# Shared and expert networks of a mixture-of-experts layer: 512 tokens a unit with features on partitions, in place of 128 tokens a unit with tokens on partitions

### What is the reference?

```python
def _ln(x, g, b):
    mu = jnp.mean(x, axis=-1, keepdims=True)
    var = jnp.mean(jnp.square(x - mu), axis=-1, keepdims=True)
    return (x - mu) * jax.lax.rsqrt(var + EPS) * g + b

x1 = jnp.einsum('btd,hd->bth', x, sw1) + sb1
x2 = jnp.einsum('btd,hd->bth', x, sw2) + sb2
sh = _ln(jax.nn.silu(x1) * x2, s_ln_g, s_ln_b)
shared_out = jnp.einsum('bth,dh->btd', sh, sw3) + sb3
x_moe = x[index_b, index_t]
...
weights = jax.nn.softmax(jnp.concatenate([shared_scores, top1_score], axis=-1), axis=-1)
shared_w, expert_w = (weights[:, 0], weights[:, 1])
shared_moe_out = shared_out[index_b, index_t] * shared_w[:, None]
h1 = jnp.einsum('md,ehd->meh', x_moe, ew1) + eb1
h2 = jnp.einsum('md,ehd->meh', x_moe, ew2) + eb2
z = _ln(jax.nn.silu(h1) * h2, sel_ln_g, sel_ln_b)
out_all = jnp.einsum('meh,edh->med', z, ew3) + eb3
expert_out = jnp.take_along_axis(out_all, top1_idx[:, None, None], axis=1)[:, 0]
expert_moe_out = expert_out * expert_w[:, None]
final_out = shared_out.at[index_b, index_t].set(shared_moe_out + expert_moe_out)
```

### What was edited?

`gated_units` and `transposed` go, and `expert_units` takes their place, one phase for 13 units of 512 tokens: four of the shared network on all tokens, one of it on the picked tokens, eight of the experts. The hidden features lie on partitions: the weights are the stationary operand, 512 tokens the moving one. The biases of the first products are per-partition operands of ScalarE and VectorE. The mean over the features is removed by a product with the matrix I - 1/128, the variance is a product of the squares with a column of 1/128, and since the deviation belongs to a token, it is applied to the rows of the last product, in the instruction that adds them up. The norm's shift and the last bias are made into one row for each network ahead of the units, and are added once. The units are staggered: the first products of unit u, the centring of u - 1, the last product of u - 2. The turned normalised rows are now made by the phase that normalises, for all 16 tiles.

```diff
-def gated_units(nc, tag, T, K, batches):
...
+def expert_plan(units):
+    plan = [("bias",), ("rows",), ("turn",)]
+    for u in range(units + 2):
+        if u < units:
+            plan.append(("h", u))
+        if u == 1:
+            plan += [("first", half) for half in range(2)]
+        if 0 <= u - 1 < units:
+            plan.append(("centre", u - 1))
+        if u >= 2:
+            plan.append(("out", u - 2))
+    return plan
+def expert_units(nc, tag, T, K, units, w, pick, values, shared):
+    plan = expert_plan(len(units))
+    banked = [x for job in plan for x in
+              ([job + (0,), job + (1,)] if job[0] == "out" else [job] if job[0] in ("bias", "rows", "turn", "first") else [])]
+    ring = Ring(banked)
+    N = E1 + 1
+    gate_ps, up_ps, centre_ps, power_ps = T.four[:, 0:2, :], T.four[:, 2, :], T.four[:, 3, :], T.heads_ps
+    names = ("ring_full0 ring_full1 ring_full2 ring_free0 ring_free1 ring_free2 tables gate_full up_full silu gated centred "
+             "squared copied power_full floor rstd coef")
     with phase(nc, tag, names) as (block, s):
...
         @block.tensor
         def _(pe):
+            for job in plan:
+                what = job[0]
+                if what == "bias":
+                    take(pe, job)
+                    pe.wait_ge(s["tables"], 6)
+                    pe.matmul(bank(job)[:, 0:D], T.beta_wide, w["w3"][:, E1, :], start=True, stop=False)
+                    give(pe.matmul(bank(job)[:, 0:D], K.ones_row, w["b3_shared"], start=False, stop=True), job)
+                elif what == "rows":
+                    take(pe, job)
+                    for k in range(N):
+                        ins = pe.matmul(bank(job)[0:N, 0:D], T.beta_rows[:, k * N:(k + 1) * N], w["w3"][:, k, :], start=k == 0,
+                                        stop=k == N - 1)
+                    give(ins, job)
+                elif what == "turn":
+                    take(pe, job)
+                    for n in range(MT):
+                        ins = pe.transpose(bank(job)[0:N, n * P:(n + 1) * P], pick[:, n, :], K.ident)
+                    give(ins, job)
+                elif what == "first":
+                    take(pe, job)
+                    consumed(pe, ("rows",))
+                    consumed(pe, ("turn",))
+                    for t in range(2):
+                        n = 2 * job[1] + t
+                        ins = pe.matmul(bank(job)[:, t * D:(t + 1) * D], T.pick_T[:, n * P:(n + 1) * P], T.bias_rows,
+                                        start=True, stop=True)
+                    give(ins, job)
+                elif what == "h":
+                    u = job[1]
+                    k, x = units[u][0:2]
+                    if u >= 2:
+                        pe.wait_ge(s["silu"], u - 1)
                     for c in range(C):
+                        ins = pe.matmul(gate_ps[:, u % 2, :], w["w12"][:, c, k, 0:H1], x[:, c, :], start=c == 0, stop=c == C - 1)
+                    ins.then_inc(s["gate_full"], 1)
+                    if u:
+                        pe.wait_ge(s["gated"], u)
+                    for c in range(C):
+                        ins = pe.matmul(up_ps, w["w12"][:, c, k, H1:2 * H1], x[:, c, :], start=c == 0, stop=c == C - 1)
+                    ins.then_inc(s["up_full"], 1)
+                elif what == "centre":
+                    u = job[1]
+                    pe.wait_ge(s["gated"], u + 1)
+                    if u:
+                        pe.wait_ge(s["squared"], u)
+                        pe.wait_ge(s["copied"], u)
+                    pe.matmul(centre_ps, T.centring, T.gated[:, u % 2, :], start=True, stop=True).then_inc(s["centred"], 1)
+                elif what == "out":
+                    u = job[1]
+                    pe.wait_ge(s["squared"], u + 1)
+                    if u:
+                        pe.wait_ge(s["floor"], u)
+                    for n in range(MT):
+                        col = MT * (u % 2) + n
+                        ins = pe.matmul(power_ps[:, col:col + 1], T.squares[:, u % 2, n * P:(n + 1) * P], T.share, start=True,
+                                        stop=True)
+                    ins.then_inc(s["power_full"], 1)
+                    pe.wait_ge(s["copied"], u + 1)
+                    for half in range(2):
+                        part = job + (half,)
+                        take(pe, part)
+                        for t in range(2):
+                            n = 2 * half + t
+                            ins = pe.matmul(bank(part)[:, t * D:(t + 1) * D], T.centred[:, u % 2, n * P:(n + 1) * P],
+                                            w["w3"][:, units[u][0], :], start=True, stop=True)
+                        give(ins, part)
         @block.scalar
         def _(act):
+            for job in plan:
+                if job[0] == "h":
+                    u = job[1]
+                    k = units[u][0]
+                    act.wait_ge(s["gate_full"], u + 1)
+                    if u >= 2:
+                        act.wait_ge(s["gated"], u - 1)
+                    act.activation(T.unit_silu[:, u % 2, :], gate_ps[:, u % 2, :], ACT.Silu,
+                                   bias=w["b12"][:, 2 * k:2 * k + 1]).then_inc(s["silu"], 1)
+                elif job[0] == "centre":
+                    u = job[1]
+                    gamma = w["norms"][:, 0:1] if units[u][0] == E1 else w["norms"][:, 2:3]
+                    act.wait_ge(s["centred"], u + 1)
+                    if u >= 2:
+                        act.wait_ge(s["power_full"], u - 1)
+                    act.activation(T.squares[:, u % 2, :], centre_ps, ACT.Square).then_inc(s["squared"], 1)
+                    if u >= 2:
+                        arrived(act, ("out", u - 2, 1))
+                    act.activation(T.centred[:, u % 2, :], centre_ps, ACT.Copy, scale=gamma).then_inc(s["copied"], 1)
         @block.gpsimd
         def _(pool):
+            for u in range(len(units)):
+                pool.wait_ge(s["floor"], u + 1)
+                pool.tensor_tensor(T.unit_rstd[:, u % 2, :], T.unit_power[:, u % 2, :], K.minus_half[:, 0:MT],
                                    ALU.pow).then_inc(s["rstd"], 1)
         @block.vector
         def _(dve):
+            dve.memset(T.beta_rows, 0.0).then_inc(s["tables"], 1)
+            dve.tensor_copy(T.beta_wide, w["norms"][:, 1:2].to_broadcast([P, P])).then_inc(s["tables"], 1)
+            dve.memset(T.share, 1.0 / H1).then_inc(s["tables"], 1)
+            dve.tensor_scalar(T.centring, K.ident, -1.0 / H1, None, ALU.add).then_inc(s["tables"], 1)
+            dve.wait_ge(s["tables"], 1)
+            dve.tensor_copy(T.beta_rows[:, 0:(E1 - 1) * (N + 1) + 1:N + 1],
+                            w["norms"][:, 3:4].to_broadcast([P, E1])).then_inc(s["tables"], 1)
+            dve.tensor_copy(T.beta_rows[:, N * N - 1:N * N], w["norms"][:, 1:2]).then_inc(s["tables"], 1)
+            for job in plan:
+                what = job[0]
+                if what == "bias":
+                    arrived(dve, job)
+                    release(dve.tensor_copy(T.bias_shared, bank(job)[:, 0:D]), job)
+                elif what == "rows":
+                    arrived(dve, job)
+                    release(dve.tensor_tensor(T.bias_rows, bank(job)[0:N, 0:D], w["b3"], ALU.add), job)
+                elif what == "turn":
+                    arrived(dve, job)
+                    release(dve.tensor_copy(T.pick_T, bank(job)[0:N, :]), job)
+                elif what == "first":
+                    arrived(dve, job)
+                    release(dve.tensor_copy(values[:, 2 * job[1]:2 * job[1] + 2, 0:D],
+                                            bank(job)[:, :].rearrange("p (t d) -> p t d", d=D)), job)
+                elif what == "h":
+                    u = job[1]
+                    k = units[u][0]
+                    dve.wait_ge(s["up_full"], u + 1)
+                    dve.wait_ge(s["silu"], u + 1)
+                    if u >= 2:
+                        dve.wait_ge(s["centred"], u - 1)
+                    dve.scalar_tensor_tensor(T.gated[:, u % 2, :], up_ps, w["b12"][:, 2 * k + 1:2 * k + 2],
+                                             T.unit_silu[:, u % 2, :], ALU.add, ALU.mult).then_inc(s["gated"], 1)
+                elif what == "out":
+                    u = job[1]
+                    k, _, rows = units[u]
+                    dve.wait_ge(s["power_full"], u + 1)
+                    dve.tensor_scalar(T.unit_power[:, u % 2, :], power_ps[:, MT * (u % 2):MT * (u % 2 + 1)], 1e-5, None,
+                                      ALU.add).then_inc(s["floor"], 1)
+                    dve.wait_ge(s["rstd"], u + 1)
+                    scale = T.unit_rstd[:, u % 2, :]
+                    if rows is None:
+                        scale = T.unit_coef[:, u % 2, :]
+                        dve.tensor_tensor(scale, T.unit_rstd[:, u % 2, :], pick[:, :, k], ALU.mult).then_inc(s["coef"], 1)
```

(118 more changed lines are left out.)

### What did one profiled run look like?

The page is one execution under the profiler, slowest core; times in us unless marked ns, Lnnn a source line. Parts: engine busy times, 40 slices in busy tenths (PEclk is TensorE's granted clock), DMA queues, the critical chain, the costliest instruction groups (busy, mean ns, idle before and its releaser), DMA issues. The chain is left out here.

```text
span 4866.8 us, 51727 instructions
## 1 busy us (share of the span) xinstructions
PE 3894.4 (80%) x18610; PEld 1848.1 (38%) x18612; DVE 2472.4 (51%) x5074; ACT 1536.7 (32%) x2233; POOL 774.8 (16%) x624
## 2 busy tenths in 40 slices
PE   4489879689888869888868988939784889786888
PEld 3233345324345513344523334524552122243444
DVE  5567551366652267753157654136545677562224
ACT  1155431135532125542125543101111465531110
POOL 0242020233020133111042202010002011020000
PEclk8699989779989969999969989969897699986556
DMA  1434100223200034300034300010003122101000
GB/s 38 81 46 55 23 21 12 37 44 55 29 9 32 16 49 61 40 9 32 1 57 60 47 11 32 1 54 0 0 0 45 18 31 31 26 1 43 0 0 18
DMA packets 73613, 141.86 MB, mean 29 GB/s; under 512 B 19845, under 2 KB 26054, under 8 KB 70854
## 3 DMA queue, kind: packets, MB, share of 16 engines
q1 hardware_dynamic: 67142, 129.57, 16.0%
q10 hardware_dynamic: 6210, 8.92, 0.5%
HBM read 43.72 MB, written 4.19 MB: 10 GB/s over the span
## 5 line engine op out<-in xcount | busy, mean ns | idle before, releaser
L855 ACT ACTIVATE dec_probs<-scores 128x1024 f32<-128x1024 f32 (+3 forms) x768 | 608.4, 810 | 586.3 <-PE scores L790 354.4
L902 DVE TENSOR_REDUCE dec_maxima<-ring 128x1 f32<-128x512 f32 (+3 forms) x1280 | 601.8, 523 | 210.5 <-PE ring L758 206.6
L787 PE MATMUL scores<-dec_stack_q,dec_stack_k 97*128 97x512 bf16 (+3 forms) x1536 | 432.6, 351 | 65.8 <-DMA dec_stack_q<-dec_shift_rows 57.1
L902 DVE TENSOR_REDUCE s_maxima<-ring 128x1 f32<-128x512 f32 x512 | 325.6, 683 | 106.7 <-PE ring L758 105.5
L758 PE MATMUL ring<-dec_hi 16*128 16x128 bf16 (+3 forms) x2304 | 258.9, 294 | 131.2 <-DVE dec_maxima L902 100.6
L1273 POOL TENSOR_TENSOR rstd<-mean_square,powers 128x8 f32<-128x8 f32 (+1 forms) x42 | 69.2, 1648 | 1780.6 <-DVE mean_square L1255 1406.5
L806 PE MATMUL heads_ps<-dec_probs,dec_values 128*17 128x512 f32 (+3 forms) x3072 | 345.3, 523 | 0.2
L855 ACT ACTIVATE s_probs<-scores 128x1024 f32<-128x1024 f32 x256 | 252.2, 1022 | 181.9 <-PE scores L787 173.8
L787 PEld LDWEIGHTS scores<-dec_stack_q,dec_stack_k 97*128 97x128 bf16 x1536 | 133.2, 100 | 437.3 <-issue 211.8
L1395 DVE TENSOR_TENSOR dec_probs<-scores,main_rows 128x512 f32<-128x512 f32 x128 | 88.4, 691 | 386.4 <-PE scores L1364 386.4
L895 DVE TENSOR_REDUCE dec_maxima<-ring 128x4 f32<-128x512 f32 x256 | 164.6, 685 | 162.3 <-PE ring L758 161.8
(11 more groups left out here) (427 smaller groups left out, 6131.6 us busy)
## 6 DMA issues: line engine op xcount, KB each, us to landing
dec_stack_q<-dec_parts SPq DMA_DIRECT2D x192, 128.0 KB, 6.5
dec_stack_k<-dec_parts SPq DMA_DIRECT2D x192, 128.0 KB, 7.0
main_rows<-main_rows SPq DMA_DIRECT2D x128, 128.0 KB, 2.3
dec_hi<-dec_parts SPq DMA_DIRECT2D x224, 32.0 KB, 5.9
s_stack_q<-s_parts SPq DMA_DIRECT2D x48, 128.0 KB, 6.5
s_stack_k<-s_parts SPq DMA_DIRECT2D x48, 128.0 KB, 7.0
dec_parts<-in_w_down SPq DMA_DIRECT2D x4, 1024.0 KB, 4.8
dec_stack_q<-in_w_gate SPq DMA_DIRECT2D x4, 1024.0 KB, 4.8
```

The costliest lines, as they stand in the source:

```text
L787: ins = pe.matmul(T.scores[:, unit % 2, u, c0:HALF], T.stack_k[0:ROWS, g % 2, j, i * P:(i + 1) * P], T.stack_q[0:ROWS, g % 2, j, h * HALF ...
L855: act.activation(T.probs[:, n % 2, 2 * a:2 * a + 2, c0:HALF], T.scores[:, unit % 2, :, c0:HALF], ACT.Exp, scale=scale).then_inc(s["exp_don ...
L902: ins = dve.tensor_reduce(T.maxima[:, source, i, j:j + 1], bank(job + (u,))[:, at:at + cols], AX.X, ALU.max, negate=True)
```

### What were the times without the change?

| what | value |
|---|---|
| time before, median of 3 runs | 4864.94 us |
| the profiled execution | 4868.73 us, span 4866.8 us |
| TensorE busy, matmul | 3894.4 us (80%) |
| VectorE busy | 2472.4 us (51%) |
| ScalarE busy | 1536.7 us (32%) |
| GpSimd busy | 774.8 us (16%) |
| mean granted TensorE clock | 0.859 of full speed |

### What happened to the run time?

Run time went down by 4.5%.

The kernel after takes 4655.89 us, median of 4 runs (4636.20 to 4660.13), against 4869.35 us for the kernel before in the same comparison: a ratio of 0.9546, 95% interval 0.9521 to 0.9570. The forecast was 4655 us within 4632 to 4740. The profiled execution took 4660.13 us, span 4658.4 us.

A forecast was written before the change was run, and what follows sets the result against it. TensorE at clock 0.50 was taken to bound the 337 us stretch; 99 us for 13 units, some 17 for the ends and 4 for turned tiles make about 120, so 4648 us, with clock losses 4655, range 4632 to 4740.

The forecast's parts named there:

- the old stretch: First turning of rows at 4477.1 us to last addition at 4813.9: 337 us, TensorE-bound at clock 0.50, to become about 120.
- The sum for a unit: One new 512-token unit on TensorE at full clock: 4.4 plus about 1.1 plus 2.1 us, 7.6 us, 99 us for 13.
- The ends: Around the new units: tables and bias rows ahead, first slow microseconds and the drain add some 17 us.
- The 16 tiles now turned in the normalising phase: In the normalising phase: turning these tiles there adds about 4 us.
- The clock: New units: much like 1.00 expected, some time lost at start and short waits; at the lower level 15 us a unit.
- The likeness: Decoder's gate and up products, laid out as the new units are, held 1.00; much the same expected in the units.
- The stagger: New units: it should hide the power on GpSimd; VectorE has about 3 us of work a unit, ScalarE about 2.
- The rival: New units: a VectorE, GpSimd and PSUM chain holds each over 26 us, about 4900 us; slower by over 1%: chance 0.01.
- the 7 set aside for the clock: New units: time lost at the start and at short waits moves the forecast from 4648 to 4655 us.

### Why was the prediction right?

**Main cause.** The stretch of the networks fell from 336.8 to 102.5 us, and the largest part of that hung on the bias products of one row. With these products alone spread over 128 rows, the old kernel's stretch took 191.7 us and its clock over the units rose from 0.53 to 0.87; with them left out it took 157.0 us. So 180 of the 234 us go with the one-row products: about 90 by the clock that they kept at 1.2 GHz behind each pause, about 55 by their own price at that clock (both by an estimate from products at the same clock, one row against 128), and 35 more by leaving them out altogether (one run). What in a product of one row held the clock down, the rows that it leaves unused or its late weights, is not shown. The last 54 us go with what the new layout does beside that, not tried one by one: no transposes, no pauses for a batch's statistics, one phase in place of five, and 13 units that TensorE runs through without a break.

**What bounds the stretch.** The prediction took the old stretch, 337 us, as bound by TensorE at a clock of 0.50 and without anything beside it. It did not say why the clock was low there, and listed the one-row products only as work that goes. That what is gained in the stretch comes off the end held: the last stage became 231 us shorter, 234 of them in that stretch, less 3 for the turned rows and 1 for a longer load and a little gained behind the units.

**The sum for a unit.** It set 7.6 us, from 4.4 for the ten records of 512 columns, 1.1 for the variance and 2.1 for the last product. Measured were 6.91 us: 4.29, 0.81 and 1.81. For the wide products and the last one rows' durations had been added up, and a group's duration holds the end of its last product, which overlaps the next one; start to start is the right measure. For the variance a row of nine columns stood in, 0.135 us a record start to start, and records of one column came every 0.10 us. VectorE's work, set at 3 us a unit, was 2.6, and ScalarE's, set at 2, was 1.9 (34.21 and 24.23 of 90 us).

**The ends.** 17 us were set for tables, bias rows, slow start and drain. The stretch less 13 units of 6.91 us leaves 12.7: 8.6 us from the first table to the first unit, 1.8 from the last product to the last addition, and the rest between the units. The 16 tiles now turned in the normalising phase were set at 4 us; from the first statistics to the next phase it went from 12.7 to 15.8 us, 3.1 more.

**The clock.** The prediction expected the new units to hold 1.00, as the decoder's gate and up products do, which are laid out alike, with some loss that moved it from 4648 to 4655 us. The units held 1.00 for all of their 90 us. The likeness gave the right level without a reason for the old one; with two products of one row put back into each new unit the clock stayed at 1.00 too (a stretch of 136.2 us), so it was the stream without pauses, and not the lack of row products, that kept it. The Trainium skill, "TensorE: Matmul & The Clock Gate", Part 1, says of the gate that "the default state is throttled, and activity releases the throttle". The kernel after agrees, and so does the old kernel with its bias products on 128 rows; the old kernel itself does not, by what the profile counts as busy: TensorE was busy for 45.96 of 51.05 us of a batch and stayed at 0.50. Here the measurement decides.

**The stagger.** It was to hide the power on GpSimd and the work of the other engines. With the units one after the other the stretch took 148.0 us in place of 102.5 (one run), with waits of 0.85 and 0.69 us in nearly every unit and a clock of 0.84. The rival, a chain through VectorE, GpSimd and PSUM that holds each unit up to over 26 us, did not arise: the chain from variance to the last addition takes 2.9 us and lies beside TensorE's 6.9.

**A hit closer than the reasoning.** The last stage gained 231 us where 210 were forecast: 9 us more from the units, 4 from the ends, 1 from the turned tiles, and the 7 set aside for the clock. The total still came out within 1 us of the forecast, which is luck: the untouched code ahead took 22.6 us longer in this profile than in that of the kernel before. In seven profiles with the same code ahead, the stage's start varies by 29 us, most of it arisen in the decoder. What sets that variation was not tried.

### What carries over to other kernels?

Look at the granted clock of the stage before counting its instructions: a stream that is busy for 46 of 51 us can still run at half the clock, and then both its pauses and the kind of its products are to be looked at. A bias that lies along partitions, as an operand of an instruction that runs anyway, costs TensorE nothing; as a product of one row it cost 1.25 us for 512 columns at full clock, and in the old stream with its pauses the products of one row went with 180 of 337 us. A stagger is worth more than the waits that it hides, since waits of under 1 us in each unit were enough to bring the mean clock to 0.84.

### What did the runs show of the hardware?

- A product of one row is dearer than one of 128 rows with the same columns: 1.05 us to the next start for 512 columns at 1.00, and 1.25 with what the product behind it loses, against 0.86; 1.15 against 0.86 us for 256 columns at 0.50. Its weights were not loaded ahead: at 0.50 the load starts with the product, where with 128 rows it starts 0.42 us before.
- In the old stream of products of 256 columns, a third to a half of them of one row, the clock did not return for the rest of the units, some 250 us, once a pause of 5.09 us had brought it down, though TensorE was then busy for 46 us on end by the profile. It had returned once, between the two passes of the shared network, behind a phase of transposes alone (16 records). With 128 rows in place of one, and the same columns, count and pauses, it returned within the next few microseconds.
- Products of one row did not bring a running clock of 1.00 down (136.2 us stretch, 1.00 throughout the units). Whether they keep a low clock from returning in the new layout is not shown: with waits the clock was 0.82, against 0.84 without the row products, but each time it was back before the next of them, and their 52 records took 0.59 to 0.69 us as at a steady 1.00.
